# Layer 0 by token halves: the first half goes through all experts beside the mixing of the second

### What is the reference?

```python
# mixing, per channel and sequence
a = a * decay + exp(k) * v;  b = b * decay + exp(k)    # forward, then again from the end
num = nf + nb - ekv + exp(u + k) * v
den = df + db - ek + exp(u + k)
y = sigmoid(x) * num / max(den, 1e-8) * (0.8 + 0.2 * tf)
# layer 0's experts: two of eight for each token
logits = y @ Wr;  w, sel = top_k(logits, 2);  w = softmax(w)
out = sum over e of gate[:, e] * (y @ We[e] + be[e])
x = x + out                                            # layer 1 mixes and routes this x
```

### Which lines change?

The segments are taken in another order, so that the first four cover tokens 0 to 511 in both channel blocks. The units run half by half, all eight experts of half 0 and then all eight of half 1; an expert's weights are loaded once for each unit, 16 loads where there were 8. Half 0 is routed after four segments, and its first units stand between the last segments of layer 0's mixing; half 1 is routed behind unit 4. Layer 1's mixing follows between the units in a written-out order, without hardware loops. The splitting of the expert biases into three bf16 parts moves from VectorE to GpSimd. ScalarE's work is reordered to match.

```diff
+ORDER = [cc * B + 2 * hh + b for hh in range(2) for cc in range(KC) for b in range(2)]
+        f0 = Ffn("f0", E, [(e, h) for h in range(2) for e in range(E)])
 # SyncE
-            for j in range(E):
-                if j >= 2:
-                    sp.wait_ge(f0.h_used, f0.free(j - 2))
-                sp.dma_start(wring[:, j % 2, 0:KC * C], t["we"][j * P:(j + 1) * P, :]).then_inc(f0.w_in[j % 2], 16)
+            for q, (e, h) in enumerate(f0.order):
+                if q >= 2:
+                    sp.wait_ge(f0.h_used, q - 1)
+                sp.dma_start(wring[:, q % 2, 0:KC * C], t["we"][e * P:(e + 1) * P, :]).then_inc(f0.w_in[q % 2], 16)
 # TensorE
-            over_pairs(pe, SEGS, add_terms, last_peeled=True)
-            for h in range(2):
-                router(0, routers[:, 0], E, h, logit_bank[h])
-            turn_gates(0, 0)
...
+            for g in range(5):
+                add_terms(g)
+            pe.wait_ge(in_const, 16 * 11)
+            router(0, routers[:, 0], E, 0, logit_bank[0])
+            add_terms(5)
+            turn_gates(0, 0)
+            add_terms(6)
+            pe.wait_ge(gT_ready, 1)
+            spread(f0, 0, *f0.order[0])
+            add_bias(0, 0, 0, True)
+            for q in range(2 * E):
+                if q + 1 < 2 * E:
+                    spread(f0, q + 1, *f0.order[q + 1])
+                unit0(q)
+                if q == 0:
+                    add_terms(7)
+                elif q == 2:
+                    router(0, routers[:, 0], E, 1, logit_bank[1])
+                elif q == 4:
+                    turn_gates(0, 1)
+                elif q == 6:
+                    add_bias(0, 0, 1, True)
 # ScalarE
-            input_sigmoid(0, 0)
-            input_sigmoid(0, 1)
-            for l in range(1, LAYERS):
-                exp_euk(l)
+            for s in range(SEGS - 1):
+                scale(0, s, s % 2)
+                if s in (1, 2):
+                    input_sigmoid(0, s - 1)
+                elif s == 4:
+                    exp_euk(1)
+                elif s == 5:
+                    exp_euk(2)
+                    exp_euk(3)
             gate_sigmoid(1, 0)
-            gate_sigmoid(2, 1)
             copy_gT(0, 0)
-            copy_gT(0, 1)
+            scale(0, SEGS - 1, 1)
             act.wait_ge(gain_ready, LAYERS)
             scale(1, 0, 0)
             scale(1, 1, 1)
+            gate_sigmoid(2, 1)
+            copy_gT(0, 1)
+            scale(1, 2, 0)
+            scale(1, 3, 1)
             input_sigmoid(1, 0)
+            scale(1, 4, 0)
             input_hi(1, 0)
+            for s in range(5, SEGS):
+                scale(1, s, s % 2)
 # GpSimd, behind the exponents of layers 1 to 3
+            pool.wait_ge(bias_in, 16 * 6)
+            for n in range(3):
+                if n:
+                    tt(biasr[:, :, :], (bias if n == 1 else biasr)[:, :, :], biasp[:, :, n - 1],
+                       ALU.subtract).then_inc(bias_step, 1)
+                ins = nc.gpsimd.tensor_copy(biasp[:, :, n], (biasr if n else bias)[:, :, :])
...
 # VectorE: sweep is forward of the next segment, then backward of this one
+            for s in range(6):
...
+                sweep(0, s)
+                quotient(0, s - 1, (s - 1) % 2)
+                if s == 4:
+                    y_mult(0, 0)
+            dve.wait_ge(blank, 4)
+            dve.wait_ge(in_const, 16 * 11)
+            route_top2(0, 0, 2)
+            sweep(0, 6)
+            weigh0(0)
+            quotient(0, 5, 1)
+            weigh0(1)
+            sweep(0, 7)
+            quotient(0, 6, 0)
+            weigh0(2)
+            quotient(0, 7, 1)
+            y_mult(0, 1)
+            weigh0(3)
+            for l in range(1, LAYERS):
+                decays(l)
+            forward(1, 0, 0)
+            weigh0(4)
+            sweep(1, 0)
...
+            route_top2(0, 1, 4)
+            weigh0(5)
+            quotient(1, 0, 0)
+            weigh0(6)
+            sweep(1, 1)
+            weigh0(7)
+            quotient(1, 1, 1)
+            weigh0(8)
+            sweep(1, 2)
+            quotient(1, 2, 0)
+            weigh0(9)
+            x_add(f0, 0)
+            sweep(1, 3)
+            weigh0(10)
+            quotient(1, 3, 1)
             y_mult(1, 0)
+            weigh0(11)
+            sweep(1, 4)
+            weigh0(12)
+            quotient(1, 4, 0)
+            sweep(1, 5)
+            weigh0(13)
+            quotient(1, 5, 1)
+            weigh0(14)
+            sweep(1, 6)
+            quotient(1, 6, 0)
+            weigh0(15)
+            sweep(1, 7)
+            quotient(1, 7, 1)
             x_add(f0, 1)
```

More of the change, by code:

```diff
@@ L24 @@
 LAYERS = 4
+FWDS = 2
+BACKS = 2
 SEGS = KC * B
@@ L193, in build, with ps_mix @@
         out_bank = [ps_g, ps_u, ps_w, ps_m]
-        def ps_mix(s, par):
-            return ([ps_w, ps_m] if isinstance(s, int) and s >= SEGS - 2 else [ps_g, ps_u])[par]
+        def ps_mix(par):
+            return [ps_g, ps_u][par]
         ps_gates = [ps_w[:, :].bitcast(BF16), ps_m[:, :].bitcast(BF16)]
@@ L215, in build @@
         dve_step = sem("dve_step")
-        bias_in, bias_split = sem("bias_in"), sem("bias_split")
+        bias_in, bias_split, bias_step = sem("bias_in"), sem("bias_split"), sem("bias_step")
         exp_in, exp_out = sem("exp_in"), sem("exp_out")
@@ L221, in build, with __init__ @@
         class Ffn:
-            def __init__(self, name, chunks):
+            def __init__(self, name, chunks, order=None):
                 self.n = chunks
-                self.order = unit_order(chunks)
+                self.order = order or unit_order(chunks)
                 self.at = {unit: q for q, unit in enumerate(self.order)}
@@ L248, in half_done @@
                 return max(q for (j, hh), q in self.at.items() if hh == h) + 1
-        f0, f1, f2 = Ffn("f0", E), Ffn("f1", CH1), Ffn("f2", CH2)
+        f0, f1, f2 = Ffn("f0", E, [(e, h) for h in range(2) for e in range(E)]), Ffn("f1", CH1), Ffn("f2", CH2)
         f0.p_ready = f0.h_ready
@@ L349, in _ @@
                              zrow[:, :].unsqueeze(1).broadcast_to([P, group, XW])).then_inc(xs_zero, 16)
-            for j in range(E):
-                if j >= 2:
-                    sp.wait_ge(f0.h_used, f0.free(j - 2))
-                sp.dma_start(wring[:, j % 2, 0:KC * C], t["we"][j * P:(j + 1) * P, :]).then_inc(f0.w_in[j % 2], 16)
+            for q, (e, h) in enumerate(f0.order):
+                if q >= 2:
+                    sp.wait_ge(f0.h_used, q - 1)
+                sp.dma_start(wring[:, q % 2, 0:KC * C], t["we"][e * P:(e + 1) * P, :]).then_inc(f0.w_in[q % 2], 16)
             for j in range(CH1):
                 if j < 2:
-                    sp.wait_ge(f0.h_used, f0.free(E - 2 + j))
+                    sp.wait_ge(f0.h_used, 2 * E - 1 + j)
                 else:
@@ L440, in spread, with add_terms, unit0 @@
                 mm(ps_w[:, :], sel[:, row, :], gT[:, h * HALF:(h + 1) * HALF], start=True, stop=True).then_inc(f.w_done, 1)
-            def add_terms(g, par):
-                if not (isinstance(g, int) and not 2 <= g < SEGS - 2):
+            def add_terms(g):
+                if g >= 2:
                     pe.wait_ge(m_step, QUOT * (g - 1))
-                for side, now in enumerate((seg(eukv, g), seg(euk[:, 0], g))):
-                    pe.wait_ge(back_step, 2 * g + side + 1)
+                for side, now in enumerate((seg(eukv, ORDER[g]), seg(euk[:, 0], ORDER[g]))):
+                    pe.wait_ge(back_step, BACKS * g + (side + 1 if BACKS == 2 else 1))
                     if side == 0:
                         pe.wait_ge(sum_step, NOWS * g + NOWS)
-                    for n, term in enumerate((both[:, par, side, :], now)):
-                        last = mm(ps_mix(g, par)[:, side * T:(side + 1) * T], ident[:, :], term,
+                    for n, term in enumerate((both[:, g % 2, side, :], now)):
+                        last = mm(ps_mix(g % 2)[:, side * T:(side + 1) * T], ident[:, :], term,
                                   start=(n == 0), stop=(n == 1))
                 last.then_inc(sum0, 1)
-            over_pairs(pe, SEGS, add_terms, last_peeled=True)
-            pe.wait_ge(in_const, 16 * 11)
-            for h in range(2):
-                router(0, routers[:, 0], E, h, logit_bank[h])
-            turn_gates(0, 0)
[L462 to L472, removed]
+            def unit0(q):
+                e, h = f0.order[q]
+                pe.wait_ge(f0.w_in[q % 2], 16 * (q // 2) + 16)
                 pe.wait_ge(f0.h_ready, q + 1)
@@ L475, in _ @@
                     for k in range(KC):
-                        last = mm(quarter(ps_acc, c, h), wring[:, e % 2, k * C + c * P:k * C + (c + 1) * P],
+                        last = mm(quarter(ps_acc, c, h), wring[:, q % 2, k * C + c * P:k * C + (c + 1) * P],
                                   hid0[:, q % 2, k, :], start=False, stop=(k == KC - 1 and e == E - 1))
                 last.then_inc(f0.h_used, 1)
+            for g in range(5):
```

(67 more changed lines are left out.)

### Where does the old version spend its time?

How to read it: one execution, slowest core, us unless ns; L and a number is a source line. 1 busy time by engine, 2 the same in 40 slices (tenths; PEclk the granted TensorE clock), 3 DMA queues, 4 the chain that set the end, 5 groups by cost and what they waited for, 6 DMA issues and landing times. The chain is left out here.

```text
span 690.0 us, 9713 instructions
## 1 busy us (share of the span) xinstructions
PE 582.2 (84%) x2528; PEld 419.6 (61%) x2528; DVE 514.6 (75%) x1005; ACT 287.7 (42%) x586; POOL 289.4 (42%) x264
## 2 busy tenths in 40 slices
PE   0665699998799987889979997999999999889980
PEld 0445244466566665545546446899878779778960
DVE  5999599966799997659996512777766767667728
ACT  4125100144323334433333121677666667566710
POOL 2980032351354552325420575377333335336530
PEclk9775699979999999899998999899999999999995
DMA  8990011120101101011121393699999999999534
GB/s 289 341 342 8 0 32 30 32 72 21 46 24 46 37 10 47 0 32 46 30 70 68 127 291 116 190 313 299 302 288 288 287 292 295 277 280 282 164 127 178
DMA packets 63500, 103.84 MB, mean 150 GB/s; under 512 B 10309, under 2 KB 35722, under 8 KB 63320
## 3 DMA queue, kind: packets, MB, share of 16 engines
q1 hardware_dynamic: 45032, 82.24, 39.2%
q10 hardware_dynamic: 12512, 12.44, 6.6%
q0 software_dynamic: 5904, 8.56, 3.9%
HBM read 81.18 MB, written 29.74 MB: 161 GB/s over the span
## 5 line engine op out<-in xcount | busy, mean ns | idle before, releaser
L1090 POOL DMA_INDIRECT y_out<-scanbuf,arena x91 | 112.2, 1233 | 125.7 <-ACT scanbuf L965 102.1
L1508 DVE TENSOR_TENSOR w_lo<-arena,w_hi 128x704 fp32r<-128x704 f32 x91 | 81.3, 893 | 59.5 <-ACT w_hi L936 59.5
L936 ACT CAST w_hi<-arena 128x704 fp32r<-128x704 f32 x91 | 71.1, 781 | 33.3 <-DMA arena<-in_w 30.7
L674 PE MATMUL ps_acc<-w_hi,xg_hi 128*128 128x352 f32 x182 | 67.0, 368 | 11.3 <-DVE w_lo L1508 6.9
L1006 POOL TENSOR_TENSOR scanbuf<-scanbuf,now_n 128x256 f32<-128x256 f32 x24 | 24.4, 1018 | 98.1 <-DVE scanbuf L1171 98.1
L476 PE MATMUL ps_acc<-work,wring 128*128 128x512 f32 x128 | 59.8, 613 | 0.4 <-DMA wring<-in_we 0.4
L674 PE MATMUL ps_acc<-w_hi,xg_lo 128*128 128x352 f32 x182 | 59.2, 325 | 0.0
L674 PE MATMUL ps_acc<-w_lo,xg_hi 128*128 128x352 f32 x182 | 59.2, 325 | 0.0
L1189 DVE RECIPROCAL scanbuf<-scanbuf 128x256 f32<-128x256 f32 x32 | 56.0, 1751 | 0.8
L1160 DVE TENSOR_TENSOR_SCAN scanbuf<-decay,arena 128x256 f32<-128x256 f32 (+1 forms) x64 | 52.6, 863 | 0.3 <-issue 0.2
L1171 DVE TENSOR_TENSOR_SCAN scanbuf<-decay,scanbuf 128x256 f32<-128x256 f32 x64 | 47.5, 774 | 7.0 <-ACT scanbuf L749 7.0
(11 more groups left out here) (221 smaller groups left out, 1326.2 us busy)
## 6 DMA issues: line engine op xcount, KB each, us to landing
arena<-in_w SPq DMA_DIRECT2D x91, 352.0 KB
arena<-in_w SPq DMA_DIRECT2D x91, 160.0 KB
xs<-zrow SPq DMA_DIRECT2D x4, 3036.0 KB, 23.1
arena<-xs ACTq DMA_DIRECT2D x46, 264.0 KB, 8.2
wring<-in_w_l SPq DMA_DIRECT2D x11, 384.0 KB, 3.0
arena<-y_out SPq DMA_DIRECT2D x8, 512.0 KB, 6.5
wring<-in_w_l SPq DMA_DIRECT2D x10, 256.0 KB, 2.7
arena<-in_w_sh SPq DMA_DIRECT2D x1, 2304.0 KB, 8.5
```

Source lines behind the costliest of these rows:

```text
L674: last = mm(gu_bank[r % 2], x, w, start=(c == 0 and n == 0), stop=(c == KC - 1 and n == 2))
L936: nc.scalar.copy(w13_hi[:, r % 2, :], w13[r]).then_inc(wt_hi, 1)
L1090: nc.gpsimd.indirect_dma_start(y_out, bass.IndirectOffsetOnAxis(ap=xg[:, j % XRING, C:C + 1].bitcast(I32), axis=0), o3[:, j % ORING, :], N ...
L1508: v.tensor_tensor(w13_lo[:, r % 2, :], w13[r], w13_hi[:, r % 2, :].bitcast(F32), ALU.subtract).then_inc(wt_lo, 1)
```

### What were the times without the change?

| | before |
|---|---|
| median of 3 runs | 690.93 us (686.2 to 692.72) |
| the profiled execution's own time | 691.82 us |
| its span in the trace | 690.0 us |
| TensorE busy | 582.2 us (84%) |
| VectorE busy | 514.6 us (75%) |
| ScalarE busy | 287.7 us (42%) |
| GpSimd busy | 289.4 us (42%) |
| mean granted TensorE clock | 0.935 |

### Faster or slower?

Change in run time: +0.57%.

| | before | after |
|---|---|---|
| median (20 runs each) | 689.73 us (685.56 to 694.97) | 693.86 us (688.26 to 697.69) |
| ratio after / before | | 1.0057, 95% interval 1.0033 to 1.0080 |
| the profiled execution, its span | 691.82 us, 690.0 us | 693.07 us, 691.3 us |
| VectorE busy | 514.6 us | 519.7 us |
| GpSimd busy | 289.4 us | 299.1 us |

The changed kernel is about 4 us (0.6%) slower.

A forecast was written before the change was run, and what follows sets the result against it. VectorE was taken to bound layers 0 and 1: about 11 us removed, 15 us of waits put back, x_add 4 late, 3 to 4 returned at layer 1's start; net about nothing, 690 us, range 682 to 697.

The forecast's parts named there:

- VectorE bounds the stage: Layers 0 and 1: both engines full, 16.60 us of VectorE and 17.00 of TensorE in 17; earlier feeding pays only while VectorE idles.
- a gap of 6.76 us: VectorE's queue before layer 0's last x_add: idle while layer 1's scans wait for ScalarE; all 6.76 us would go.
- 2.7 us of bias splits: VectorE's queue, 62.29 to 65.00 us: splitting the expert biases there would go, saving 2.7 us.
- 1.5 us of loop overhead: VectorE's queue before the last x_add: loop overhead would go, an estimated 1.5 us.
- 3 us for the sigmoid of the first half's gates: First half's routing: stalls some 3 us, as ScalarE runs the sigmoid behind the third exponential, whose input GpSimd finishes at 48.6.
- 4 ahead of the first weighing: Weighing expert 0: VectorE idles about 4 us until TensorE adds segment 6's terms, four pairs of 1.06 us at low clock.
- 3.5 ahead of the third: Third weighing: VectorE waits 3.5 us behind TensorE's additions for segment 7.
- three times 1.2 for GpSimd's adds: Three sweeps followed directly by their quotients: each quotient waits for GpSimd's adds, 1.2 us apiece.
- The last x_add near 147 us: End of layer 0: the last x_add comes near 147 us, 4 late against 142.67.
- Layer 1's start returns 3 to 4 us: Start of layer 1: the first half's router, gate and weights no longer wait, returning about 3 to 4 us.
- The rest of the kernel is unchanged; net about nothing, 690 us: Whole kernel: nothing else changes, so the net is about nothing and the time 690 us; within 1% given chance 0.60.
- If TensorE gets the full clock earlier, the stalls shrink to 5 us: 681 us: TensorE's additions: at an earlier full clock they take half as long, stalls shrink to 5 us, time 681 us.

### Why was the prediction right or wrong?

The main cause: VectorE's queue from layer 0's first scan to its last x_add (the addition that hands x to layer 1) got longer. It took 131.7 to 132.0 us after the change and 125.5 to 127.9 before, 3.8 to 6.6 us more; layer 1's start gives back about 3, and the kernel ends 4.1 us later by the medians (693.86 against 689.73, ratio 1.0057 with an interval of 1.0033 to 1.0080). That the end follows this queue is shown by taking waits out of it. With something else written between each of three sweeps (a segment's scans) and the quotient that follows it, the stretch was 128.9 us, layer 3's first router began 2.1 to 2.4 us earlier than in the changed kernel, and the time was 691.8 us. With two segments' additions on TensorE left out as well, it was 125.5, 5.5 to 5.8 us earlier, and 688.1 us, ratio 0.9976. The size is accounted for only in part: at layer 3's router the changed kernel is 0.8 to 3.4 us late by its traces, and where the rest of the 4.1 us arises is open.

- *VectorE bounds the stage, so feeding TensorE earlier pays only as far as VectorE stops idling.* Right. The first unit started at 64.1 instead of 77.1 us and the end came no earlier.
- *The removed part: a gap of 6.76 us, 2.7 us of bias splits, 1.5 us of loop overhead, 11 in all.* This is the step that failed. The gap was read from one execution in which the first unit ran mostly at the low clock (5.92 us). In a second trace of the same kernel the unit took 3.60 us and the gap was 4.26; so it was in the trace with the splits alone moved. No run shows the loop overhead of 1.5 us; of the idle time before the change, 0.97 us are five short gaps between layer 0's looped instructions (0.17 to 0.22 us each) that the new order doesn't have. And the sum left out that the same work would take VectorE longer. Its busy time should have fallen by the 2.7 us of the splits; it rose by 3.5 us, 6.2 more than expected. Of that, 2.2 us lie in the scans, 1.6 in the routing, 1.4 in layer 1's quotients and 0.9 in the token numbers. Most of these instructions run beside GpSimd's, but only the routing's part is tested: with the splits back on VectorE its busy time was 120.5 us, 117.9 without the splits' own 2.65, against 119.5 with them on GpSimd, so about 1.7 us came from GpSimd's splits.
- *Waits put back: 3 us for the sigmoid of the first half's gates, 4 ahead of the first weighing, 3.5 ahead of the third, three times 1.2 for GpSimd's adds, 1 for spreads: 15.* Mis-sized in part. The wait ahead of the first weighing was 3.73 us, that for a spread 0.95 and those for the adds 3.70; 1.41 for the first scaling (0.24 before) wasn't foreseen: 9.8 in all. The third weighing had no wait, since TensorE ran segment 7's additions at the high clock (0.59 us a pair). The sigmoid's wait lay hidden under routing steps that GpSimd held up; where nothing held them up it was 0.92 us.
- *The last x_add near 147 us.* It came at 146.43 and 146.44, but by two errors that cancel: VectorE's busy time was 6.2 us more than expected, and its idle time rose by 0.6 us (11.9 to 12.5) where 15 less the gap's 6.76 and the loops' 1.5, 6.7 us, was expected. A right sum doesn't prove its terms.
- *Layer 1's start returns 3 to 4 us.* Right in the main: from x_add to the transposes of layer 1's gates 19.4 and 20.1 us after, 22.9 and 22.6 before.
- *The rest of the kernel is unchanged; net about nothing, 690 us.* Wrong by 4 us. The sum was taken against an x_add at 142.67 us; in the second trace the kernel before had it at 140.41. By the first pair of traces the kernels are 0.2 us apart at layer 1's transposes, by the second pair 3.5.
- *If TensorE gets the full clock earlier, the stalls shrink to 5 us: 681 us.* It came in part: segment 7's additions ran at the high clock and cost no wait, segment 6's at the low one (1.06 us a pair) and cost 3.73 us.

The move of the splits is not the cause: alone, in the old order, it gave 687.6 us, ratio 0.9974 (0.9937 to 1.0011), which may be a gain. The new order with the splits on VectorE gave 1.0051 (1.0028 to 1.0075). Nor are the eight additional weight loads: between 60 and 147 us of the changed kernel's two traces, no wait of TensorE is ended by a load.

Open: how often the kernel before starts its first unit at the low clock, and whether layer 2's start is 1 us slower after the change (22.9 us from router to transposes in three of five traces of the new order and its variants, 22.0 and 21.9 in two; 21.7 to 22.0 in three traces of the old order). Layer 3 alone, from its first half's router to the end, takes 332.7 us in one execution of the kernel before and 329.4 in another, so single traces don't settle differences of that size.

### What carries over to other kernels?

Where two engines are both full, starting one of them earlier gains nothing unless the other's queue gets shorter; add up that queue, its busy time and its idle time apart, between two events that both kernels have. When in-order queues are interleaved by hand, put independent work between an instruction of another engine and the one that waits for its result: three pairs written back to back cost 3.7 us of waiting here. Before a gap in one trace is booked as gain, look at a second execution: this one was 6.76 us in one and 4.26 in another. And a sum of waits is not enough: the same work took VectorE 6.2 us longer here in the new order.

### What did the runs show of the hardware?

VectorE's instructions grew beside GpSimd without showing any wait: routing steps of 0.29, 0.29 and 0.19 us took 1.13, 0.65 and 0.60 us, each ending within 0.15 us of the end of a GpSimd instruction. The Trainium skill, "SBUF — State Buffer", section "Who interferes with whom", says that a VectorE instruction with two inputs in SBUF contends with a GpSimd instruction that reads SBUF, calls the ports that the two share an exclusive lock, and says, of VectorE's modes that take both port pairs, that whoever issues first has them for the whole instruction while the other is blocked. By that rule the trace agrees for these three steps: GpSimd's instructions start at 52.22, 53.51 and 54.08, VectorE's behind them at 52.40, 53.61 and 54.30. It doesn't agree in full for GpSimd's exponents of 128x1024, 24.56 us for six: five of VectorE's eight pairs of scans beside them kept their 1.24 to 1.26 us, and three took 1.83 to 2.06.

The clock at which one and the same unit starts isn't fixed: in the kernel before, TensorE ran the first unit in 5.92 us in one execution and in 3.60 us in another, after the same instructions (granted clock 0.63 and 0.78 between 69 and 86 us). Such a start costs 2.5 us of VectorE's time here (the gap of 6.76 against 4.26), more than half of the difference that was to be explained.
